# Softmax chunk statistics moved partly from VectorE to GpSimd, output weights in two buffers

### What is the reference?

```python
def attn(x, w_kv_down, w_kv_up, w_q, w_out):          # x: (1, 2048, 128), 16 heads of 64, f32
    latent_kv = x @ w_kv_down                          # rank 128
    kv = latent_kv @ w_kv_up
    k, v = kv[..., :HD], kv[..., HD:]
    q = x @ w_q
    att = einsum('bqhd,bkhd->bhqk', q, k) * HEAD_SIZE ** -0.5   # per head
    att = softmax(where(causal, att, -inf), axis=-1)
    return einsum('bhqk,bkhd->bqhd', att, v).reshape(...) @ w_out
def ffn(x, w_gate, w_up, w_down):                      # 128 -> 352 -> 128
    # fp4_linear: blocks of 16 of x and w are put on the FP4 grid, scaled back, then x @ w.T
    h = silu(fp4_linear(x, w_gate)) * fp4_linear(x, w_up)
    return fp4_linear(h, w_down)
x = layernorm(x + attn(x, ...)); out = layernorm(x + ffn(x, ...))
```

### What was edited?

Of the chunk statistics of groups with several chunks, three small element-wise products and differences go to GpSimd: the shift (step D), the product of factors and row sums (R), and the scales (C). The two reductions and the reciprocal stay on VectorE. The scheduler has the new steps with 300 ns each, and its small additions are changed, so the order of all engines' work is laid out anew. Groups of one chunk are scaled by the reciprocal itself, which VectorE writes to `inverse`. The output weights of a pair go into one of two buffers, so a pair's load no longer waits for the last projection of the pair before it. The diff, without its small parts for semaphores and buffers:

```diff
@@ -102,14 +102,15 @@
 
 
 CHANGE = {"PE": 140, "ACT": 1300}
-HOLD = {"PE": 50, "ACT": 0}
+HOLD = {"PE": 50, "ACT": -500}
 
 TURN, STAY = 55, 25
 
-LEAN = {"ycopy": 150, "S": -300, "pcopy": -300, "turn0": -300, ("pcopy", "DVE"): 200, "e1": -150, "turn1": -75,
-        "P": -75, "silu": -75, "tc0": -75, "sum": -75, "e0": -300, ("tcopy", "DVE"): 200, "max": -150,
-        "vcopy": -75, "F": 300, "add": -150, "down": -300, "X": 75, "prod": 75, "V": 75, "ln0a": 150, "ln1a": 600,
-        "ln0b": -75, "M": -75, "q1": 75, "O": -75, "ln1b": -75, "tc1": 150, "up": -75}
+LEAN = {"ycopy": 75, "S": -300, "pcopy": 600, "turn0": -300, ("pcopy", "DVE"): -100, "e1": -75, "turn1": -75,
+        "P": -75, "silu": -75, "tc0": -150, "sum": -75, "e0": -600, ("tcopy", "DVE"): 200, "max": -150, "F": 300,
+        "add": -75, "X": -75, "prod": -75, "ln0a": -1000, "ln1a": -600, "ln0b": -300, "M": -75, "q1": 75,
+        "O": -75, "ln1b": 150, "tc1": -75, "up": -300, "D": 75, "fin0": -300, "fin1": 600, "exp": -75, "R": 600,
+        "scale": -300, "N": 75, "C": 75}
 
 
 def feed_forward_steps(steps):
...
@@ -258,15 +259,19 @@
                         steps[("exp",) + it + (h,)] = Step(("ACT",), 243 + 0.83 * m, [max_of(it + (h,))], 0, mode="exp")
             exps = [("exp", p, g, t, c, h) for t in range(GT) for c in range(nc) for h in range(2)]
             if nc > 1:
-                steps[("F", p, g)] = Step(("DVE",), 420, [max_of(e[1:]) for e in exps], 1)
-                steps[("X", p, g)] = Step(("ACT",), 130, [("F", p, g)], 0, mode="exp")
-                steps[("N", p, g)] = Step(("DVE",), 730, [("X", p, g)] + exps, 1)
+                steps[("F", p, g)] = Step(("DVE",), 200, [max_of(e[1:]) for e in exps], 1)
+                steps[("D", p, g)] = Step(("POOL",), 300, [("F", p, g)], 0)
+                steps[("X", p, g)] = Step(("ACT",), 220, [("D", p, g)], 0, mode="exp")
+                steps[("R", p, g)] = Step(("POOL",), 300, [("X", p, g)] + exps, 0)
+                steps[("N", p, g)] = Step(("DVE",), 420, [("R", p, g)], 1)
             else:
-                steps[("N", p, g)] = Step(("DVE",), 160, exps, 1)
+                steps[("N", p, g)] = Step(("DVE",), 180, exps, 1)
+            if nc > 1:
+                steps[("C", p, g)] = Step(("POOL",), 300, [("N", p, g)], 0)
             for c in range(nc):
                 m = chunk(GT * g, c)[1] + chunk(GT * g + 1, c)[1]
                 it = ("scale", p, g, c)
-                steps[it] = Step(("POOL",), 2 * (250 + 1.06 * m), [("N", p, g)] + follow(last_scale), 1)
+                steps[it] = Step(("POOL",), 2 * (250 + 1.06 * m), [("C" if nc > 1 else "N", p, g)] + follow(last_scale), 1)
                 last_scale = it
         for g in ORDERS_OF_PAIRS[p]:
             for u in units_of(g):
...
@@ -574,7 +581,7 @@
                 sp.dma_start(w_vp[:, :], w_kv_up[:, bass.ds(p * P + HD, P)]).then_inc(wv_loaded, 16)
 
             def load_o(p):
-                sp.dma_start(w_op[:, :], w_out[bass.ds(p * P, P), :]).then_inc(wo_loaded, 16)
+                sp.dma_start(w_op[p % 2][:, :], w_out[bass.ds(p * P, P), :]).then_inc(wo_loaded[p % 2], 16)
 
             sp.dma_start(resid[:, 0:8, :], x_t[:, 0:8, :]).then_inc(x_loaded[0], 16)
             sp.dma_start(w_d[:, :], w_kv_down).then_inc(wd_loaded, 16)
...
@@ -589,6 +596,7 @@
             sp.dma_start(wgu_n[0:96, 5, :], w_up[256:FF, :]).then_inc(ffw_loaded, 16)
             sp.dma_start(wd_n, w_down).then_inc(ffw_loaded, 16)
             load_o(0)
+            load_o(1)
 
             wait_filled(sp, ("P", 0) + PROJECTIONS[-1])
             load_qk(1)
...
@@ -598,8 +606,9 @@
                 if p < LAST:
                     wait_filled(sp, ("P", p) + PROJECTIONS[-1])
                     load_qk(p + 1)
-                wait_filled(sp, ("O", p - 1, ORDERS_OF_PAIRS[p - 1][-1]))
-                load_o(p)
+                if p < LAST:
+                    wait_filled(sp, ("O", p - 1, ORDERS_OF_PAIRS[p - 1][-1]))
+                    load_o(p + 1)
             for x, g in enumerate(LAST_ORDER):
                 sp.wait_ge(normed[1], x + 1)
                 sp.dma_start(out_t[:, g * GT:(g + 1) * GT, :], res[x % 2]).then_inc(stored[x % 2], 16)
...
@@ -632,14 +641,39 @@
             pool.affine_select(out=full, in_=full, compare_op=ALU.is_ge, fill=MASKED, base=HEAD - 2,
                                pattern=[[0, HEAD]], channel_multiplier=-1).then_inc(consts_made, 1)
 
+            def shifts(p, g):
+                nc_ = n_chunks(g)
+                pool.wait_ge(lowest_ready, count(("F", p, g)))
+                pool.tensor_tensor(shift[:, g, :, :, 0:nc_],
+                                   lowest[:, g, :, :].unsqueeze(3).to_broadcast([P, GT, 2, nc_]),
+                                   negmax[:, g, :, :, 0:nc_], ALU.subtract).then_inc(shift_ready, 1)
+
+            def products(p, g):
+                nc_ = n_chunks(g)
+                last = [i for i in ORDERS["ACT"] if i[:3] == ("exp", p, g)][-1]
+                wait_read(pool, ("S",) + last[1:5], last[5])
+                pool.wait_ge(factor_ready, count(("X", p, g)))
+                pool.tensor_tensor(rowsum[:, g, :, :, 0:nc_], factor[:, g, :, :, 0:nc_], rowsum[:, g, :, :, 0:nc_],
+                                   ALU.mult).then_inc(product_ready, 1)
+
+            def row_scales(p, g):
+                nc_ = n_chunks(g)
+                pool.wait_ge(inverse_ready, count(("N", p, g)))
+                pool.tensor_tensor(scales[:, g, :, :, 0:nc_], factor[:, g, :, :, 0:nc_],
+                                   inverse[:, g, :, :].unsqueeze(3).to_broadcast([P, GT, 2, nc_]),
+                                   ALU.mult).then_inc(scales_ready, 1)
+
             def scale_rows(p, g, c):
-                pool.wait_ge(scales_ready, count(("scales", p, g)))
+                if n_chunks(g) > 1:
+                    pool.wait_ge(scales_ready, count(("C", p, g)))
+                else:
+                    pool.wait_ge(inverse_ready, count(("N", p, g)))
                 for t in range(GT):
                     a, m = chunk(GT * g + t, c)
                     for h in range(2):
                         row = probs_of[g][:, t, h, a:a + m]
-                        pool.tensor_scalar(row, row, scales[:, g, t, h, c:c + 1], 1.0, ALU.mult,
-                                           ALU.mult).then_inc(rows_scaled, 1)
+                        by = scales[:, g, t, h, c:c + 1] if n_chunks(g) > 1 else inverse[:, g, t, h:h + 1]
+                        pool.tensor_scalar(row, row, by, 1.0, ALU.mult, ALU.mult).then_inc(rows_scaled, 1)
 
             def rsqrt(w, x, g):
                 pool.wait_ge(var_ready[w], x + 1)
...
@@ -662,6 +696,12 @@
                 for it in ORDERS["POOL"]:
                     if it[0] == "scale":
                         scale_rows(*it[1:])
+                    elif it[0] == "R":
+                        products(*it[1:])
+                    elif it[0] == "D":
+                        shifts(*it[1:])
+                    elif it[0] == "C":
+                        row_scales(*it[1:])
                     elif it[0] in ("rs0", "rs1"):
                         rsqrt(int(it[0][2]), it[1], LAST_ORDER[it[1]])
                     elif it == ("finw", 0):
...
@@ -711,7 +751,7 @@
                                accum_out=rowsum[:, g, t, h, c:c + 1]).then_inc(bank_free[bank_of(use, h)], 1)
 
             def factors(p, g):
-                act.wait_ge(shift_ready, count(("F", p, g)))
+                act.wait_ge(shift_ready, count(("D", p, g)))
                 nc_ = n_chunks(g)
                 act.activation(factor[:, g, :, :, 0:nc_], shift[:, g, :, :, 0:nc_],
                                ACT.Exp).then_inc(factor_ready, 1)
...
@@ -798,35 +838,23 @@
                                                 ALU.max, negate=True)
                 ins.then_inc(max_ready, 1)
 
-            def shifts(p, g):
-                nc_ = n_chunks(g)
+            def lowest_of_chunks(p, g):
                 last = [i for i in ORDERS["DVE"] if i[:3] == ("max", p, g)][-1]
                 dve.wait_ge(max_ready, count(last))
-                dve.tensor_reduce(lowest[:, g, :, :], negmax[:, g, :, :, 0:nc_], AX.X, ALU.min).then_inc(lowest_ready, 1)
-                dve.wait_ge(lowest_ready, count(("F", p, g)))
-                dve.tensor_tensor(shift[:, g, :, :, 0:nc_],
-                                  lowest[:, g, :, :].unsqueeze(3).to_broadcast([P, GT, 2, nc_]),
-                                  negmax[:, g, :, :, 0:nc_], ALU.subtract).then_inc(shift_ready, 1)
-
-            def row_scales(p, g):
-                nc_ = n_chunks(g)
-                last = [i for i in ORDERS["ACT"] if i[:3] == ("exp", p, g)][-1]
-                wait_read(dve, ("S",) + last[1:5], last[5])
-                if nc_ == 1:
-                    dve.reciprocal(scales[:, g, :, :, 0], rowsum[:, g, :, :, 0]).then_inc(scales_ready, 1)
+                dve.tensor_reduce(lowest[:, g, :, :], negmax[:, g, :, :, 0:n_chunks(g)], AX.X,
```

(47 more changed lines are left out.)

### Where does the old version spend its time?

How to read it: one execution, slowest core, us unless ns; L and a number is a source line. 1 busy time by engine, 2 the same in 40 slices (tenths; PEclk the granted TensorE clock), 3 DMA queues, 4 the chain that set the end, 5 groups by cost and what they waited for, 6 DMA issues and landing times.

```text
span 909.8 us, 25066 instructions
## 1 busy us (share of the span) xinstructions
PE 857.0 (94%) x9993; PEld 554.8 (61%) x9993; DVE 696.8 (77%) x1484; ACT 669.0 (74%) x1911; POOL 434.4 (48%) x720
## 2 busy tenths in 40 slices
PE   7899999999999999989999999989998999998964
PEld 3455666657755766547755766547754766566743
DVE  3898676976699767977587767986588676998885
ACT  3988686887697777857597777867595767996643
POOL 0164834663407940753437540753447341529633
PEclk9999999999999999999999999999999999998986
DMA  3000000000000000000000000000000000000000
GB/s 86 8 5 2 8 2 8 2 8 2 7 2 1 8 2 7 2 6 3 8 1 2 8 2 7 2 8 1 8 1 2 3 1 4 2 2 1 20 0 30
DMA packets 10114, 6.45 MB, mean 7 GB/s; under 512 B 784, under 2 KB 10000, under 8 KB 10000
## 3 DMA queue, kind: packets, MB, share of 16 engines
q1 hardware_dynamic: 10000, 4.85, 1.9%
HBM read 3.75 MB, written 1.05 MB: 5 GB/s over the span
## 4 chain that ended last, share of the span: by engine, by line
PE 84%; DVE 5%; POOL 4%; ACT 4%; issue 3%; DMA 1%; SPq 0%; ACTq 0%; POOLq 0%; DVEq 0%
PE ring L980 27%; PE y_ps L1023 25%; PE ring L1005 15%; PE ring L950 7%; PE ring L1037 3%; PE ring L962 3%; POOL probs L641 3%; ACT probs L709 2%; PE ring L1118 1%; DVE negmax L797 1%; PE ring L988 1%; DMA resid<-in_L_attn_x_dram 1%; PE ring L1100 1%; POOL rstd L646 1%; POOL x_lat L657 1%
## 5 line engine op out<-in xcount | busy, mean ns | idle before, releaser
L641 POOL TENSOR_SCALAR probs<-probs,scales 128x512 f32<-128x512 f32 (+3 forms) x640 | 393.2, 637 | 378.2 <-DVE scales L827 347.3
L709 ACT ACTIVATE probs<-ring,negmax 128x512 f32<-128x512 f32 (+3 forms) x640 | 389.1, 636 | 43.2 <-DVE negmax L797 37.1
L797 DVE TENSOR_REDUCE negmax<-ring 128x1 f32<-128x512 f32 (+3 forms) x576 | 309.0, 602 | 29.8 <-PE ring L980 24.1
L980 PE MATMUL ring<-kT,qT 64*128 64x512 f32 (+3 forms) x1280 | 283.2, 555 | 5.4 <-ACT probs L709 4.1
L1023 PE MATMUL y_ps<-turned,v 128*64 128x256 f32 (+1 forms) x2304 | 257.4, 370 | 0.0
L1023 PEld LDWEIGHTS y_ps<-turned,v 128*64 128x64 f32 x2304 | 158.0, 137 | 76.0 <-issue 5.3
L980 PEld LDWEIGHTS ring<-kT,qT 64*128 64x128 f32 x1280 | 113.6, 186 | 118.1 <-issue 90.0
L785 DVE COPY turned<-ring 128x512 f32<-128x512 f32 (+1 forms) x228 | 139.7, 661 | 58.9 <-PE ring L1005 56.7
L683 ACT COPY turned<-ring 128x512 f32<-128x512 f32 (+1 forms) x348 | 170.9, 579 | 11.6 <-PE ring L1005 10.8
L1005 PE MATMUL ring<-ident,probs 64*128 64x64 f32 x4352 | 160.1, 226 | 9.9 <-issue 5.0
L1005 PEld LDWEIGHTS ring<-ident,probs 64*128 64x128 f32 x4352 | 147.7, 140 | 26.5 <-issue 20.4
(11 more groups left out here) (94 smaller groups left out, 557.6 us busy)
## 6 DMA issues: line engine op xcount, KB each, us to landing
resid<-in_L_attn_x_dram SPq DMA_DIRECT2D x2, 512.0 KB, 4.6
out_dram<-ffn SPq DMA_DIRECT2D x8, 128.0 KB, 1.8
w_qp<-in_L_attn_w_q_dram SPq DMA_DIRECT2D x8, 64.0 KB, 1.9
w_kp<-in_L_attn_w_kv_up_dram SPq DMA_DIRECT2D x8, 64.0 KB, 2.1
w_vp<-in_L_attn_w_kv_up_dram SPq DMA_DIRECT2D x8, 64.0 KB, 2.0
w_op<-in_L_attn_w_out_dram SPq DMA_DIRECT2D x8, 64.0 KB, 1.8
ffn<-in_L_ffn_w_down_dram SPq DMA_DIRECT2D x1, 176.0 KB, 2.9
ffn<-in_L_ffn_w_gate_dram SPq DMA_DIRECT2D x1, 128.0 KB, 3.3
```

The costliest lines, as they stand in the source:

```text
L641: pool.tensor_scalar(row, row, scales[:, g, t, h, c:c + 1], 1.0, ALU.mult, ALU.mult).then_inc(rows_scaled, 1)
L709: act.activation(probs_of[g][:, t, h, a:a + m], banks[bank_of(use, h)][:, 0:m], ACT.Exp, bias=negmax[:, g, t, h, c:c + 1], scale=1.0, accu ...
L797: ins = dve.tensor_reduce(negmax[:, g, t, h, c:c + 1], banks[bank_of(use, h)][:, 0:m], AX.X, ALU.max, negate=True)
L980: ins = pe.matmul(into[h][:, 0:m], qT[rows, i * P:(i + 1) * P], kT[rows, a:a + m], start=True, stop=not end)
```

### How long did it take before?

| | before |
|---|---|
| median of 2 timed runs | 912.88 us (911.93 to 913.82) |
| profiled execution, its own time | 911.65 us |
| its span | 909.8 us |
| PE busy | 857.0 us, 94% |
| DVE busy | 696.8 us, 77% |
| ACT busy | 669.0 us, 74% |
| POOL busy | 434.4 us, 48% |
| mean granted TensorE clock | 0.98 |
| share of the chain that ended last | PE 84%, DVE 5%, POOL 4%, ACT 4%, issue 3% |

### What happened to the run time?

Run time stayed within half a per cent, up by 0.34%.

| | before | after |
|---|---|---|
| timed, median | 915.12 us (42 runs, 906.95 to 923.0) | 916.72 us (43 runs, 915.5 to 917.71) |
| span of the trace | 909.8 us | 914.2 us |
| PE, DVE busy | 857.0, 696.8 us | 857.8, 647.0 us |
| ACT, POOL busy | 669.0, 434.4 us | 668.8, 463.6 us |

The ratio is 1.0034, 95% interval 1.002 to 1.0048: a little slower, far from the 899 us that was forecast. (The ratio leaves out executions over 1.5% above the fastest, 9 of the 42 before, and compares means.) With more runs the kernel before has a median of 915.12 us and not 912.88; what stands out is its spread of 16 us beside 2.2 us after. Its trace is of one of its quicker executions (911.65 us), so the two traces lie 4.4 us apart where the medians lie 1.6 apart.

What follows compares the result with a forecast made beforehand. TensorE was taken to bound the attention stage, busy for 94% of the span. From 912.9 us, three stalls took off 15.3 and GpSimd's tail work added 1.6, giving 899 us, range 888 to 910.

Steps and rivals of the forecast that it cites:

- The mechanism of the stalls: Attention stage: a 6.15 us shift on VectorE is held by a train of fifteen GpSimd scales, leaving TensorE idle 3.42 us.
- The size of the stalls: TensorE in attention: three stalls, each 3.4 us idle plus 1.7 us from a lower clock, 15.3 us gained in all.
- The clock term: At each stall, the granted clock falls to 0.83 over 10 us, costing TensorE 1.7 us more.
- The small operations on GpSimd: Three operations of about 0.27 us each, for 48 groups 39 us more on GpSimd, hidden in the attention stage.
- their cost in the tail: After the last scores GpSimd is on the path; six operations of the last two groups give back 1.6 us.
- The step that failed: Feed-forward tail: its new order may move the end by some us either way; no amount in the sum.
- the scheduler lays the other work out around a shift that waits in GpSimd's list: The scheduler knows GpSimd works in order, so it plans around a waiting shift, unlike the hold on VectorE; no size given.
- The second buffer: Output projections: the waits are not for output weights, so a second buffer is worth about nothing in this order.
- The prediction's way to a slower time: Shifts queue behind scale trains in seven later pairs: four more 5.1 us stalls, about 935 us; slower by over 2% 0.05.

### Why was the prediction wrong?

**The main cause.** The forecast was 899 us, within 888 to 910, and the changed kernel took 916.72 us, against 915.12 before. By the traces it gained 9.7 us up to the values projection of the last pair of heads, and its new order of the last pair and the feed-forward part took 14.1 us more than the old one. Taking operations and order apart shows that it is the order:

| | order of before | order of after |
|---|---|---|
| small operations on VectorE | 154.5 us | 169.6 us |
| small operations on GpSimd | 155.2 us | 168.6 us |

(From the start of the second half of the last pair's values projection to the end of the span, one trace each.) With only the scheduler's additions for feed-forward steps and its ScalarE HOLD put back, the changed kernel took 906.89 us in place of 916.72, and 160.3 us from that projection to the end; TensorE's waits for quantised activations fell from 18.7 to 8.7 us. Not all of that was gained, as its waits for ScalarE's copies ahead of the projection down rose from 2.3 to 7.0; its idle time in this stretch was 27.2 us before, 37.8 in the changed kernel and 29.7 in this one. (The other 3.5 us of the 14.1 are the same work taking longer, 130.8 us busy against 127.3 before.) The other 5.8 us over 154.5 come from the rest of the change; no run took them apart. Putting back alone one of those additions (ln0a, the statistics of the first layer norm, -1000 to +150) gave 918.05 us, so which of the others, or which of them together, lose the time stays open.

**The price stood in the kernels.** `lay_out` also returns the end time of every step by its own assumed durations (`ENDS`). From the start of that values projection to the last step these give 139.3 us for the kernel before, 150.2 for the changed one, and 144.6 with the feed-forward additions and HOLD put back; measured were 154.5, 168.6 and 160.3. With the new steps and all of the old additions and HOLD they give 140.3. So 10.9 of the 14.1 us could be had before any run, and by the scheduler's own count the additions and HOLD make 9.9 of them. For the one addition put back alone they give 149.4, 0.8 us less than for the changed kernel, where the run took 1.9 us more.

One place at the end shows how such an order loses time, here 3.4 of the 14.1 us. These are VectorE's rows of the kernel before near the end, and then of the changed kernel:

```profile
893.56 0.53 DVE L853 TENSOR_SCALAR ffn<-ffn 128x704 uint32<-128x704 uint32 x1
894.00 0.48 DVE L869 BATCH_NORM_STATS2 stats<-ffn 128x6 f32<-128x128 f32 x2
...
895.03 0.89 DVE L858 SCALAR_TENSOR_TENSOR ffn<-ffn 128x704 f32<-128x704 f32 x1
895.96 0.89 DVE L860 SCALAR_TENSOR_TENSOR ffn<-ffn 128x704 f32<-128x704 f32 x1
898.19 0.42 DVE L935 TENSOR_TENSOR ffn<-ring,x_lat 128x256 f32<-128x256 f32 x1 [1.35 <-ACT ffn L733]
```

```profile
894.56 0.53 DVE L881 TENSOR_SCALAR ffn<-ffn 128x704 uint32<-128x704 uint32 x1
898.16 0.42 DVE L963 TENSOR_TENSOR ffn<-ring,x_lat 128x256 f32<-128x256 f32 x1 [3.07 <-PE ring L1146]
898.61 0.49 DVE L897 BATCH_NORM_STATS2 stats<-ffn 128x6 f32<-128x128 f32 x2
...
899.49 0.89 DVE L886 SCALAR_TENSOR_TENSOR ffn<-ffn 128x704 f32<-128x704 f32 x1
900.41 0.89 DVE L888 SCALAR_TENSOR_TENSOR ffn<-ffn 128x704 f32<-128x704 f32 x1
```

The uint32 operation is the fifth of VectorE's seven steps of a quantisation, and the two long SCALAR_TENSOR_TENSOR are the last two. Before, the first of them starts 1.5 us after it, and the sum of the group ahead comes behind both. In the changed kernel the sum of the group ahead (L963), and its statistics, stand first: VectorE idles 3.07 us for TensorE's result, and the quantisation ends at 901.3 us. With the same gap of 1.5 us as before, it would have ended at about 898 (894.56 + 1.5 + two steps of 0.9), an estimate. The projection down of the last group waits for it, and for GpSimd's last multiplication behind it, ahead of which GpSimd's list now has the layer norm of the group ahead. From the end of the quantisation to the end of the span it is 12.9 us in both kernels. With the feed-forward additions put back the order at this place is the old one again. The other 10.7 us were lost ahead of this place.

**The mechanism of the stalls was right.** The prediction read a shift of 6.15 us on VectorE as held by a train of GpSimd scales. All three such shifts of the kernel before end within 0.02 us of the end of a train, some nine operations after they start, and in the traces with shifts on GpSimd none takes over 0.23 us. What decides whether a shift is held stays open: in a second trace of the same kernel, at the same place in the order and 8.6 us into the train as in the first, one took 0.35 us. The Trainium skill, page "SBUF — State Buffer", section "Who interferes with whom", says that a VectorE instruction with two SBUF inputs contends with a GpSimd instruction that reads SBUF, and that a tensor_reduce on trn2 never does. The trace agrees: the shift has two such inputs, and the reduction ahead of it, with one, never takes over 170 ns in 48 times.

**The size of the stalls was nearly right.** Three stalls were put at 3.4 us of idle TensorE and 1.7 us of lower clock each, 15.3 us; by the lengths of the pairs they gave back 5.4, 3.7 and 5.4, 14.5 us. The clock term did not hold for each of them. Over 15 us around the stall the granted clock was 0.89 and 0.91 at the two of 5.4 us, and 1.00 at the one of 3.7, which is close to the idle time alone. Nor did the gain stay whole until the tail: the new order lost 4.8 us in other pairs, for which the sum had no term, so 9.7 us were left.

**The small operations on GpSimd were sized well.** 0.27 us each was assumed, and means of 0.20 to 0.26 by shape were measured, 29 us in all where 39 were assumed; their cost in the tail was put at 1.6 us, and with the old order kept it is 0.7.

**The step that failed** is the sentence that the new feed-forward order may move the end by some us either way: it was left out of the sum as a term of zero, and the range of 888 to 910 us leaned on it. It was 14.1 us. The diff showed additions changed by up to 1200 in the part of the kernel where TensorE is idle for many microseconds and chains through four engines set the end; the rows ahead of the prediction gave no price for that order. That the scheduler lays the other work out around a shift that waits in GpSimd's list did hold: in the new order a pair took 99.46 us. With the moved operations put into the old order it took 102.1 us, the last values projection came 2.3 us later than in the kernel before, and the kernel took 914.93 us. The new order with all these operations on VectorE had no shift over 2.5 us and pairs of 99.9 us, reached that projection 6.2 us earlier than the kernel before, and took 920.60 us. So of the 9.7 us gained up to there 6.2 come in these traces with the order alone, and none with the move alone; the stalls were read rightly, but the move was not the only way out of them. With that order and the old feed-forward additions it came out: 906.89 us, 0.9882 of the kernel before (0.9836 to 0.9929), still above the 899 us of the forecast.

**The second buffer** of output weights was said to be worth nothing. That fits: with the shift alone moved, the old order and one buffer, the output projections waited 1.0 us in all, and with all three operations moved, the old order and two buffers, 1.0 us as well. It was not tried by itself.

**The prediction's way to a slower time** (shifts queue behind scale trains) is not what happened in the changed kernel: there ScalarE waits 2.0 us in all for shifts. It did happen when the old order was kept, as many short waits: 33.1 us in 21 places.

### What carries over to other kernels?

When a diff changes the numbers that a scheduler goes by, price the new order stage by stage before anything runs; the scheduler's own end times for both orders are a first price. Look above all at the last stage, where the bounding engine idles: a fix in the steady part says nothing about it. To find where a gain went, cut both traces at a piece of work that they share, and compare the time on each side. To tell an operation's cost from that of its order, run both mixed forms, operations in the old order and the order with old operations.

### What did the runs show of the hardware?

A VectorE operation with two SBUF inputs that starts inside a back-to-back train of GpSimd operations is sometimes held until the train's end: 6.15 us, about nine scales of 0.69 us. In the two traces of the kernel before, the same shift, at the same 8.6 us into its train, took 6.15 us once and 0.35 us once. The Trainium skill, page "SBUF — State Buffer", section "SBUF: two separate sides", says that whoever starts first "gets the pair for the whole instruction". By that rule the shift would get in after one scale, at most 0.7 us; the trace agrees for the 0.35 us and not for the 6.15, and the measurement decides.
